# Working out each tile's expert behind the routing's one-hots instead of ahead of the slots

## What was changed

The three instructions that work out the tiles' experts, and the signal behind them, stand at the end of `place` instead of ahead of the slots. Both routings use `place`.

```diff
@@ def place(n, r):
                 link(v.tensor_tensor_scan(cum_b[:, :, :].rearrange("p k e -> p (k e)"),
                                           keep_b[:, :, :].rearrange("p k e -> p (k e)"),
                                           n_b[:, :, :].rearrange("p k e -> p (k e)"), 0.0, ALU.mult, ALU.add))
-                link(v.tensor_tensor(cmp_s[:, :, :, :], tile_b[:, :, :, :],
-                                     cum_b[:, :, 0:E - 1].rearrange("p k (o e) -> p k o e", o=1
-                                                                    ).to_broadcast([P, 2, T0, E - 1]), ALU.is_ge))
-                link(v.tensor_reduce(eid_f[:, :], cmp_s[:, :, :, :].rearrange("p k t e -> p t k e"), AX.XY, ALU.add))
-                v.tensor_scalar(eid[n][:, :], eid_f[0:1, :], -float(E - 1), None, ALU.add).then_inc(r["eid"], 1)
                 v.tensor_scalar(from_e[:, :], cum_b[:, 0, :], float(FT), None, ALU.mult)
                 link(sub(d_e[:, :], cum_b[:, 0, :], n_b[:, 0, :]))
...
                     v.tensor_tensor(oha[:, c, 1, :, :], oh_a[:, c, :, :], turned_row(turn_q[:, c, :], COLS), ALU.mult)
                     v.tensor_tensor(ohb[:, c, :, :], iota_q[:, :, :], turned_row(sb_f[:, c, :], P), ALU.is_equal).then_inc(r["hot"], 1)
+                link(v.tensor_tensor(cmp_s[:, :, :, :], tile_b[:, :, :, :],
+                                     cum_b[:, :, 0:E - 1].rearrange("p k (o e) -> p k o e", o=1
+                                                                    ).to_broadcast([P, 2, T0, E - 1]), ALU.is_ge))
+                link(v.tensor_reduce(eid_f[:, :], cmp_s[:, :, :, :].rearrange("p k t e -> p t k e"), AX.XY, ALU.add))
+                v.tensor_scalar(eid[n][:, :], eid_f[0:1, :], -float(E - 1), None, ALU.add).then_inc(r["eid"], 1)
```

## The computation

```python
logits = xf @ router_w.T
topk_p, topk_i = jax.lax.top_k(softmax(logits), 2)
topk_p = topk_p / topk_p.sum(axis=-1, keepdims=True)
for e in range(8):
    mask = (topk_i == e).any(axis=-1)
    mean_w = w_tok.sum() / cnt            # one weight per expert
    h = silu(xf @ gw[e].T) * (xf @ uw[e].T)
    out = out + mask[:, None] * (h @ dw[e].T) * mean_w
```

## Where the time went without the edit

| what | value |
|---|---|
| time, median of 3 runs | 819.17 us (818.87 to 820.7) |
| the profiled execution's own time | 821.27 us |
| its span | 819.5 us |
| TensorE, VectorE, ScalarE, GpSimd busy | 89%, 70%, 59%, 37% |
| first routing: inversion on TensorE | 181.84 to 186.95 us |
| first routing: first gather on GpSimd starts | 188.66 us |
| first routing: TensorE turns the gathered rows | 195.19 us |
| first routing: first expert product | 197.26 us |
| second routing: last one-hot ends | 641.76 us |
| second routing: SyncE first reads an expert number | 641.8 us |

### Its profile

The page is one execution under the profiler, slowest core; times in us unless marked ns, Lnnn a source line. Parts: engine busy times, 40 slices in busy tenths (PEclk is TensorE's granted clock), DMA queues, the critical chain, the costliest instruction groups (busy, mean ns, idle before and its releaser), DMA issues.

```text
span 819.5 us, 13933 instructions
## 1 busy us (share of the span) xinstructions
PE 728.2 (89%) x4956; PEld 643.1 (78%) x4956; DVE 576.3 (70%) x1013; ACT 483.9 (59%) x824; POOL 304.8 (37%) x305
## 2 busy tenths in 40 slices
PE   5898998967999999999999999997796978877884
PEld 5666776756999999999999999995574677867874
DVE  6767764586768787868688868774857747646847
ACT  2466666333658677767677767673366535646751
POOL 9457557303212213213113222110606345675540
PEclk9899999987999999999999999999888989997998
DMA  5000101146557577858577758545201845776738
GB/s 177 1 2 0 37 16 52 52 168 227 202 185 255 212 237 242 286 188 267 187 256 250 271 183 289 184 159 166 91 2 55 296 131 178 227 247 185 215 114 295
DMA packets 56662, 139.02 MB, mean 170 GB/s; under 512 B 6929, under 2 KB 25490, under 8 KB 56594
## 3 DMA queue, kind: packets, MB, share of 16 engines
q1 hardware_dynamic: 49106, 117.67, 43.7%
q0 software_dynamic: 7488, 20.46, 7.5%
HBM read 117.39 MB, written 20.71 MB: 169 GB/s over the span
## 4 chain that ended last, share of the span: by engine, by line
PE 61%; DVE 17%; ACT 7%; issue 6%; POOL 4%; DMA 3%; another core or an unknown queue 2%; SPq 0%; POOLq 0%; DVEq 0%; ACTq 0%
PE ps L347 55%; DVE w_lo L1227 6%; ACT w_hi L816 3%; DMA wr<-in_w1gu 2%; POOL p_lo L702 2%; PE ps L2244 1%; DVE h_lo L1227 1%; PE ps L2200 1%; ACT h_hi L816 1%; DVE hf L1820 1%; DVE x_a L1244 1%; DMA xnb<-y_d 1%; DMA xr<-xn_d,gat 1%; DVE x_all L1857 1%
## 5 line engine op out<-in xcount | busy, mean ns | idle before, releaser
L1227 DVE TENSOR_TENSOR w_lo<-wr,w_hi 128x1024 fp32r<-128x1024 f32 (+1 forms) x192 | 219.9, 1158 | 44.1 <-ACT w_hi L816 38.9
L816 ACT ACTIVATE w_hi<-wr 128x1024 fp32r<-128x1024 f32 (+1 forms) x192 | 190.7, 998 | 18.9 <-DMA wr<-in_w 8.8
L347 PE MATMUL ps<-xe_hi,w_hi 128*128 128x256 f32 x600 | 174.3, 290 | 7.6 <-issue 6.0
L347 PE MATMUL ps<-xe_hi,w_lo 128*128 128x256 f32 x600 | 171.5, 286 | 0.0
L347 PE MATMUL ps<-xe_lo,w_hi 128*128 128x256 f32 x600 | 171.5, 286 | 0.0
L721 POOL DMA_INDIRECT y_d<-ye,sca x39 | 42.3, 1085 | 276.7 <-ACT ye L979 272.2
L347 PE MATMUL ps<-w_hi,h_hi 128*128 128x256 f32 x422 | 125.0, 296 | 12.8 <-DVE h_lo L1227 11.0
L347 PEld LDWEIGHTS ps<-xe_hi,w_hi 128*128 128x128 f32 x600 | 116.9, 195 | 11.3 <-issue 7.3
L347 PE MATMUL ps<-w_lo,h_hi 128*128 128x256 f32 x422 | 119.8, 284 | 0.3 <-issue 0.3
L347 PE MATMUL ps<-w_hi,h_lo 128*128 128x256 f32 x422 | 119.7, 284 | 0.0
L347 PEld LDWEIGHTS ps<-xe_lo,w_hi 128*128 128x128 f32 x600 | 117.0, 195 | 0.0
(11 more groups left out here) (334 smaller groups left out, 1446.4 us busy)
## 6 DMA issues: line engine op xcount, KB each, us to landing
wr<-in_w SPq DMA_DIRECT2D x144, 512.0 KB, 4.4
wr<-in_w1gu SPq DMA_DIRECT2D x24, 512.0 KB
wr<-in_w1d SPq DMA_DIRECT2D x24, 256.0 KB
xn_d<-xnb SPq DMA_DIRECT2D x8, 512.0 KB, 3.5
wr<-y_d SPq DMA_DIRECT2D x8, 512.0 KB, 7.6
x_all<-in_x SPq DMA_DIRECT2D x4, 512.0 KB, 6.0
xm_d<-xnb SPq DMA_DIRECT2D x4, 512.0 KB, 3.2
xnb<-y_d SPq DMA_DIRECT2D x4, 512.0 KB, 5.6
```

The source lines that it names most:

```text
L347: return nc.tensor.matmul(out, w, x, start=start, stop=stop, skip_group_check=True)
L816: return s.activation(o, i, ACT.Copy)
L1227: return v.tensor_tensor(o, a, b, ALU.subtract)
```

## On the chip

Run time stayed within half a per cent, up by 0.47%.

The changed kernel takes 826.99 us (median of 30 runs) against 821.09 us for the kernel before in the same rounds (30 runs). The ratio is 1.0047, 95% interval 1.0025 to 1.0070, so about 3.9 us slower (2.1 to 5.7). Nine runs of the changed kernel and one of the kernel before lay more than 1.5% over their fastest and are not in the ratio, which is why it is smaller than the medians' distance of 5.9 us.

The account below looks back on a forecast made before the run. The prediction took the kernel as bound by when TensorE, 89% busy, can begin the experts' products, behind a VectorE chain in the first routing. Sum: 819.17 + 5.1 - 0.1 = 824.2 us, range 822.6 to 826.3.

Parts of the forecast that it names:

- The gain on the slots: First routing, VectorE: everything up to the last one-hot about 1.2 us earlier, the inversion ending near 185.8 instead of 186.95.
- The delay of the weights: First routing: expert numbers, which release SyncE's weight loads, ready at 183.7 instead of 175.25, 8.45 us later.
- the delay of the tables: First routing, VectorE: tables start at 192.1 instead of 186.99, behind two w_lo instructions; 5.1 us later, passed on to TensorE.
- the experts started at the lower clock: TensorE, first routing: possible extra loss after resting some 6 us longer ahead of its filler products; not in the sum.
- The second routing: Numbers read only from 641.8, behind SyncE's stores; the gather waits for the stores, not the tables; 0 to -0.3 us.
- The rival with a faster end: First routing: weights split before the inversion ends, only the 1.2 us gain stays, 818.0 us; faster 0.03, within 0.2% 0.05.

## Review

### Why the prediction was right

The prediction was 824.2 us from 819.17, 5.0 us slower, with a range of 822.6 to 826.3. Measured was 3.9 us slower (2.1 to 5.7).

**The main cause.** The instructions that were moved away do not only cost VectorE time: what they compute releases SyncE's weight loads. With the expert numbers ready at 183.8 instead of 175.3 us, the first weights were rounded by ScalarE at 188.38 instead of 180.04. VectorE has two instructions on those weights in front of the row tables, with which GpSimd gathers each tile's rows for TensorE to turn and multiply. They used to fill its wait for the inversion; now they made it wait 5.71 us, and the tables began at 191.87 instead of 186.99, though the inversion had ended at 185.93. Gather, turn and first expert product came later by the same, the product by 5.57 us (5.43 counted from the start of the routing), and TensorE, full from there on, carried it through the layer (last scatter 568.7 instead of 563.1).

**What shows it.** With the numbers late in the first routing only, the kernel was 0.58% slower (0.25 to 0.91%), with tables, first product and last scatter, counted from the start of the routing, within 0.2 us of the fully changed kernel. With the numbers still late, but tables and rows put ahead of the weights in VectorE's and ScalarE's programs and TensorE kept busy with four more filler products, the first layer took 389.9 us from the start of the routing, against 395.6 with the change and 390.2 before. With the tables alone put ahead it was 393.7, with tables and rows but without the extra filler products 391.4. So what cost was the ready work that stood behind late weights in the queues, and the clock that TensorE's rests lost. The late loads are not free by themselves either: in the three kernels with the tables ahead, 7.5 to 7.7 us passed from the first gather to the turn of its rows instead of 6.5, with the DMA engines full (busy share 1.02 from 190 to 195 us, 0.59 before), which used up nearly all that the earlier inversion had gained. All this is read from one trace of each kernel; the times of the reordered and filled kernel (0.15% over the kernel before, -0.23 to 0.53%) agree with it but do not prove it, as their interval overlaps that of the change. The tables put first in the kernel before changed nothing (390.3). The Trainium skill, page "PSUM — Partial Sum Buffer", section "Engine vs sequencer instructions", says that the queues of ScalarE, VectorE and GpSimd are strictly first in, first out; the trace agrees, in the tables' 5.9 us between the end of their input and their start.

**The terms.** The gain on the slots was put at 1.2 us; the inversion ended 1.0 us earlier, and nothing of it was left, because the path no longer went through it. The delay of the weights was put at 8.45 us and measured at 8.34. The tables were put at 192.1 and came at 191.87.

**The term that was too small.** The prediction carried the delay of the tables, 5.1 us, unchanged to the first product, without a term for the clock; it only said that more was possible if the experts started at the lower clock. The clock did cost, at another place: TensorE rested 9.05 us instead of 3.15 ahead of the filler products, these ran at 1.2 GHz almost throughout, took 5.47 us instead of 4.51, and the turn of the rows queued behind them. The delay grew from 4.88 us at the gather to 5.57 at the first product. The experts themselves began at the full 2.4 GHz. The Trainium skill, page "TensorE: Matmul & The Clock Gate", section "What's actually happening", says that 1.2 GHz is the default and that activity releases the throttle; the trace agrees as to the levels, with a granted clock of 0.50 or 1.00 in every stretch in which it did not change.

**The second routing.** It was put at 0 to -0.3 us, as SyncE has its stores to issue first and the gather waits for them. The trace bears that out as to the waits: the first weight load came 1.39 us behind the last store in both kernels, and the gather came 17.26 us after the routing's start instead of 17.10. There was no gain in it: the first expert product of layer 1 came 25.70 us after that start instead of 25.29, which is within the spread of the other kernels (25.3 to 25.8 with early numbers, 25.0 to 25.8 with late ones). The time of the kernel with late numbers in the second routing only was 0.38% below that before (0.04 to 0.71%), which no row of that routing explains; the medians of all runs differ by half of that, 0.20%, and this stays open.

**The size.** In the trace layer 0 lost 5.4 us, in the times the kernel lost 3.9 (2.1 to 5.7), and the medians of all runs lie 5.9 apart. The prediction's 5.0 is within all of this, so its path is confirmed, but its size only to within some 2 us. Where the 1.5 us between the layer and the ratio went is not shown; they are less than the spread of what follows: from the first expert product of layer 1 to the end the eight profiles took between 157.0 and 164.9 us, with no order by the change (before 164.1, changed 162.1).

**The rival with a faster end** was that the weights would land and be split before the inversion ended, leaving a gain of 1.2 us. For that the prediction wanted the first load 5 us quicker, on a path that took only 4.8 us from the numbers to the first split; so by its own figures the rival was ruled out, and the rows after the change say the same. With 2.48 us for the two instructions on VectorE and 1.06 us for ScalarE's rounding, the rounding would have had to start near 182.4 for the tables to follow the inversion at 185.93, but the numbers themselves were ready only at 183.76. It started at 188.38, 4.6 us behind the numbers, where it had been 4.8 before (175.25 to 180.04).

### What to carry to other kernels

An instruction is not off the path because its engine has a wait later on that would hold it: look at who waits for its result, and at what that engine's product stands in front of. Here 1.25 us of instructions were moved to save 1.2 us and cost 5.4 in the layer, since weights that came 8 us later met queues in which the work on them stood ahead of work that was ready. When inputs come in a new order, put the consumers in that order on every engine at once: the tables alone gave back 1.9 us of 5.4, tables and rows gave 4.2, and filling TensorE's rests the remainder, all by the length of the layer in one trace each.

### What the runs showed of the hardware that I had not expected

- Short rests just after the clock has risen can lose it again. The kernel before and the kernel with tables and rows first both rested 1.41 us ahead of the first expert product; the first went on at the full clock, the second fell to 0.51 for the next 2 us. Their rests were not alike ahead of the turn of the rows: 0.13 us in the first, 0.77 in the second. With 0.52 us ahead of the turn and 2.65 ahead of the product the clock was low for 5.9 us of expert products (198.44 to about 204.3); with 0.56 and 0.72 it stayed up.
- With weight loads filling the DMA engines, 7.53 to 7.65 us passed from the first gather to the turn of its rows, against 6.53 with the engines busy for 0.59 of the time.
- Twelve equal filler products took 4.51, 4.89, 4.98, 4.99, 5.14 and 5.47 us in different profiles. The clock rose with five of the twelve still to come in the shortest (granted 0.54 from 192 to 194 us and 1.00 behind that, in the kernel before) and only at the end of the longest (0.52 from 199 to 201, in the changed one).
- Over the eight profiles the span from the first expert product of layer 1 to the end varied by 8 us (157.0 to 164.9), while the span from the first routing to the last scatter of layer 0 repeated within 0.2 us in kernels with the same first routing. Why that last stage varies so was left open.
